# A new order of the steps on five engines, and seventeen filling matmuls for twelve, in a gated cross-attention and expert block

**Profile.** One profiled execution on the slowest core, in us unless ns is written; L12 is line 12 of the kernel. 1 busy time (PEld: TensorE's weight loads), 2 busy tenths in 40 slices (PEclk: granted clock), 3 DMA queues, 4 the chain that ended last, 5 costly groups with the idle time before them and its releaser, 6 DMA issues.

```text
span 136.5 us, 2682 instructions; the slowest of 8 cores (132.8 to 136.5 us)
## 1 busy us (share of the span) xinstructions
PE 127.3 (93%) x942; PEld 108.8 (80%) x944; DVE 99.4 (73%) x253; ACT 69.1 (51%) x152; POOL 67.6 (50%) x82
## 2 busy tenths in 40 slices
PE   6977989889999999999999999999999999999992
PEld 2444656779788889889888878898988999999991
DVE  2477998959588999879355497998739546576693
ACT  4348587865776764893124653356413252314430
POOL 4436745979139922540049987449257553420000
PEclk9999999856999999999999999999999999999998
DMA  4899677910074998000058804996300000020002
GB/s 104 227 304 236 152 243 178 289 44 2 8 248 169 388 321 323 16 2 9 20 135 110 197 5 91 167 180 234 140 0 0 0 2 0 5 79 0 0 0 77
DMA packets 7789, 16.05 MB, mean 118 GB/s; under 512 B 1152, under 2 KB 3424, under 8 KB 7776
## 3 DMA queue, kind: packets, MB, share of 16 engines
q1 hardware_dynamic: 7488, 15.34, 41.0%
q10 hardware_dynamic: 288, 0.54, 1.2%
HBM read 15.32 MB, written 0.56 MB: 116 GB/s over the span
## 4 chain that ended last, share of the span: by engine, by line
PE 64%; DVE 13%; DMA 9%; issue 4%; POOL 4%; ACT 3%; SPq 0%; DVEq 0%; POOLq 0%; ACTq 0%
PE ffn_ps L1037 12%; PE ffn_ps L1038 11%; PE ffn_ps L1039 11%; PE att_ps L1037 7%; PE att_ps L1039 7%; PE att_ps L1038 7%; DMA resid<-in_x 4%; DMA spread<-combine_rows 3%; DVE scores L854 3%; PE att_ps L1076 2%; DMA combine_rows<-combine_t 2%; POOL act L587 2%; POOL wd_lo L595 2%; PE att_ps L1104 1%; ACT k_block L656 1%
## 5 line engine op out<-in xcount | busy, mean ns | idle before, releaser
L587 POOL TENSOR_TENSOR act<-act,spread 128x512 f32<-128x512 f32 (+1 forms) x20 | 23.1, 1162 | 28.3 <-DVE act L957 17.8
L1037 PE MATMUL ffn_ps<-x2t_hi,w_hi 128*128 128x256 f32 (+1 forms) x86 | 28.6, 332 | 0.7 <-DVE x2t_lo L899 0.6
L1038 PE MATMUL ffn_ps<-x2t_lo,w_hi 128*128 128x256 f32 (+1 forms) x86 | 28.0, 325 | 0.0
L1039 PE MATMUL ffn_ps<-x2t_hi,wgu_lo 128*128 128x256 f32 (+1 forms) x86 | 27.9, 325 | 0.0
L421 DVE TENSOR_TENSOR h_lo<-act,h_hi 128x512 fp32r<-128x512 f32 (+1 forms) x20 | 16.0, 814 | 10.3 <-ACT h_hi L768 10.3
L768 ACT ACTIVATE h_hi<-act 128x512 fp32r<-128x512 f32 (+2 forms) x22 | 11.1, 524 | 20.4 <-POOL act L587 19.4
L595 POOL TENSOR_TENSOR wd_lo<-raw,w_hi 128x256 fp32r<-128x256 f32 (+1 forms) x22 | 19.0, 880 | 0.0
L1037 PEld LDWEIGHTS ffn_ps<-x2t_hi,w_hi 128*128 128x128 f32 x86 | 17.2, 200 | 2.2 <-issue 1.2
L733 ACT ACTIVATE w_hi<-raw 128x768 fp32r<-128x768 f32 x21 | 17.1, 840 | 2.6 <-PE att_ps L1039 2.6
L757 ACT ACTIVATE act<-ffn_ps 128x256 f32<-128x256 f32 (+2 forms) x24 | 10.8, 450 | 14.9 <-PE ffn_ps L1039 9.8
L1039 PEld LDWEIGHTS ffn_ps<-x2t_hi,wgu_lo 128*128 128x128 f32 x86 | 17.3, 201 | 1.0
(11 more groups left out here) (147 smaller groups left out, 275.2 us busy)
## 6 DMA issues: line engine op xcount, KB each, us to landing
raw<-in_weights SPq DMA_DIRECT2D x21, 384.0 KB, 7.8
spread<-combine_rows SPq DMA_DIRECT2D x7, 512.0 KB, 7.9
k_block<-in_keys SPq DMA_DIRECT2D x8, 128.0 KB, 4.3
v_raw<-in_values ACTq DMA_DIRECT2D x2, 264.0 KB, 4.5
v_raw<-in_values SPq DMA_DIRECT2D x2, 264.0 KB, 4.2
resid<-in_x SPq DMA_DIRECT2D x4, 128.0 KB, 7.0
spread<-combine_rows SPq DMA_DIRECT2D x2, 256.0 KB, 4.2
out<-resid SPq DMA_DIRECT2D x4, 128.0 KB, 1.7
```

What stands on the lines that cost most here:

```text
L587: nc.gpsimd.tensor_tensor(values, values, weight, ALU.mult).then_inc(weighted, 1)
L1037: nc.tensor.matmul(out_ap, a_hi, b_hi, start=first, stop=False, skip_group_check=True)
L1038: nc.tensor.matmul(out_ap, a_hi, b_lo, start=False, stop=False, skip_group_check=True)
L1039: return nc.tensor.matmul(out_ap, a_lo, b_hi, start=False, stop=last, skip_group_check=True)
```

**Starting point.**

| what | value |
|---|---|
| time before, median of 3 runs | 137.46 us (136.82 to 137.93) |
| the profiled execution's own time | 138.16 us |
| its span, the slowest core (core 0) | 136.5 us |
| spans of cores 0 to 7 | 136.5, 135.6, 133.6, 132.8, 132.8, 134.0, 135.6, 134.9 us |
| mean granted TensorE clock of cores 0 to 7 | 0.972, 0.985, 1.000, 1.000, 1.000, 0.999, 0.986, 1.000 |
| TensorE busy (PE) | 127.3 us, 93% of the span |
| VectorE busy (DVE) | 99.4 us, 73% |
| ScalarE busy (ACT) | 69.1 us, 51% |
| GpSimd busy (POOL) | 67.6 us, 50% |
| chain that ended last, by engine | PE 64%, DVE 13%, DMA 9%, issue 4%, POOL 4%, ACT 3% |
| the twelve filling matmuls behind pair 1's `project` | 23.98 us, together 1.54 us |
| first matmul behind them (`gate_up:0`) | 26.09 us |

**Computes.**

```python
def reference(x, ctx_2048, g_xattn, g_ffn, ...):
    x = x + tanh(g_xattn[0]) * mha(layernorm(x), ctx_2048, ctx_2048)   # 16 heads, causal
    h = layernorm(x)
    probs = softmax(h @ w_router)
    topk_w, topk_ids = top_k(probs, 4)
    combine = sum(one_hot(topk_ids, 16) * (topk_w / sum(topk_w))[..., None], axis=1)
    act = silu(einsum('th,ehf->tef', h, w_gate)) * einsum('th,ehf->tef', h, w_up)
    moe_out = einsum('tef,efh->th', act * combine[:, :, None], w_down)
    shared = (silu(h @ w_sh_gate) * (h @ w_sh_up)) @ w_sh_down
    return x + tanh(g_ffn[0]) * (moe_out + sigmoid(h @ w_sh_expert_gate) * shared)
```

**Change tried.** It puts the steps of all five engines in a new order and raises the filling matmuls of 128 columns behind pair 1's `project` from 12 to 17. No step is added or dropped, and no function changes. TensorE now takes `keys:1` ahead of `queries:1`, `project:0` and `route:0` around `queries:2` and ahead of `score:2`, and `weigh:0` ahead of `gate_up:0`. VectorE takes `keys:0` ahead of `norm1:1`, `hidden_in:0` ahead of `weights:1`, and `choose:0 mask0:2 combine:0` ahead of `hidden_in:1`, where `mask1:2 choose:0` stood ahead of it. ScalarE takes `keys:1` ahead of `query_copy:1`, `center1:2` behind `hidden_in:0`, and `route_exp:0` ahead of `hidden_in:1`. The later part of the tables is in a new order too.

```diff
     "PE":
-        "keys:0 queries:0 score:0 queries:1 keys:1 score:1 turn0:0 turn1:0 value0:0 value1:0 turn0:1 turn1:1 "
-        "value0:1 value1:1 queries:2 project:0 score:2 route:0 project:1 gate_up:0 weigh:0 route:1 gate_up:1 "
-        "gate_up:2 weigh:1 turn0:2 turn1:2 value0:2 value1:2 queries:3 gate_up:3 down:0 score:3 down:1 "
-        "project:2 gate_up:4 route:2 down:2 gate_up:5 gate_up:6 weigh:2 turn0:3 down:3 turn1:3 value0:3 "
-        "value1:3 gate_up:7 gate_up:8 gate_up:9 project:3 down:4 down:5 route:3 gate_up:10 down:6 down:7 "
-        "weigh:3 down:8 down:9 gate_up:11 gate_up:12 gate_up:13 gate_up:14 down:10 down:11 down:12 gate_up:15 "
...
+        "keys:0 queries:0 score:0 keys:1 queries:1 score:1 turn0:0 turn1:0 value0:0 value1:0 turn0:1 turn1:1 "
+        "value0:1 value1:1 project:0 queries:2 route:0 score:2 project:1 weigh:0 gate_up:0 route:1 gate_up:1 "
+        "gate_up:2 weigh:1 turn0:2 turn1:2 queries:3 value0:2 value1:2 gate_up:3 gate_up:4 down:0 score:3 "
+        "down:1 project:2 down:2 down:3 route:2 gate_up:5 gate_up:6 weigh:2 turn0:3 turn1:3 value0:3 value1:3 "
+        "gate_up:7 gate_up:8 gate_up:9 project:3 down:4 down:5 route:3 gate_up:10 down:6 down:7 weigh:3 "
+        "down:8 gate_up:11 gate_up:12 gate_up:13 down:9 gate_up:14 down:10 down:11 down:12 down:13 gate_up:15 "
...
     "SP":
-        "load_keys:2 load_values:2 load_values:3 weights:4 weights:5 load_keys:3 weights:6 weights:7 "
-        "weights:8 combine:0 weights:9 weights:10 spread:0 spread:1 weights:11 weights:12 weights:13 "
...
+        "load_keys:2 load_values:2 weights:4 weights:5 weights:6 load_keys:3 weights:7 weights:8 weights:9 "
+        "combine:0 load_values:3 spread:0 weights:10 weights:11 weights:12 weights:13 weights:14 weights:15 "
...
     "Pool":
-        "pack:0 root1:1 shift0:0 shift1:0 shift0:1 pack:1 shift1:1 root1:2 root2:0 root1:3 root2:1 weights:0 "
-        "weights:1 pack:2 shift1:2 shift0:2 weights:2 weights:3 pack:3 weights:4 weights:5 root2:2 weights:6 "
-        "weights:7 hidden_in:2 shift0:3 shift1:3 weights:8 weights:9 root2:3 weigh:6 hidden_in:3 weigh:7 "
...
+        "root1:1 shift0:0 shift1:0 pack:0 shift0:1 shift1:1 pack:1 root2:0 root1:2 root1:3 root2:1 pack:2 "
+        "weights:0 weights:1 shift0:2 shift1:2 weights:2 weights:3 weights:4 weights:5 weights:6 root2:2 "
+        "pack:3 weights:7 weights:8 hidden_in:2 shift0:3 shift1:3 weights:9 weigh:6 root2:3 hidden_in:3 "
...
     "ACT":
-        "flatten:0 keys:0 query_copy:0 flatten:1 query_copy:1 keys:1 exp0:0 gates:0 weights:0 exp1:0 "
-        "turned0:0 turned1:0 exp0:1 exp1:1 turned0:1 turned1:1 center1:2 weights:1 center2:0 query_copy:2 "
-        "hidden_in:0 center2:1 weights:2 hidden_in:1 route_exp:0 weights:3 weights:4 divide:0 center1:3 "
-        "weigh:0 weights:5 exp1:2 route_exp:1 exp0:2 tanh:0 tanh:1 divide:1 tanh:2 weigh:1 turned0:2 "
...
+        "flatten:0 keys:0 query_copy:0 flatten:1 gates:0 keys:1 query_copy:1 exp0:0 weights:0 exp1:0 "
+        "turned0:0 weights:1 turned1:0 exp0:1 exp1:1 turned0:1 turned1:1 weights:2 center2:0 hidden_in:0 "
+        "center1:2 query_copy:2 center2:1 route_exp:0 hidden_in:1 weights:3 divide:0 weights:4 weigh:0 "
+        "center1:3 weights:5 exp0:2 tanh:0 route_exp:1 exp1:2 divide:1 tanh:1 tanh:2 weigh:1 hi:0 turned0:2 "
...
     "DVE":
-        "norm1:0 center1:0 norm1:1 keys:0 center1:1 mask0:0 mask1:0 mask0:1 mask1:1 norm1:2 norm1:3 scale0:0 "
-        "scale1:0 center1:2 residual:0 scale0:1 scale1:1 center2:0 residual:1 weights:1 center1:3 hidden_in:0 "
-        "gates:0 center2:1 mask1:2 choose:0 hidden_in:1 combine:0 mask0:2 weights:2 choose:1 weights:4 "
-        "combine:1 gated:0 gated:1 gated:2 scale0:2 lo:0 scale1:2 lo:1 residual:2 lo:2 weights:5 center2:2 "
-        "mask0:3 mask1:3 gated:3 choose:2 lo:3 combine:2 gated:4 gated:5 weights:7 weights:8 lo:4 lo:5 "
...
+        "norm1:0 center1:0 keys:0 norm1:1 mask0:0 center1:1 mask1:0 mask0:1 mask1:1 scale0:0 norm1:2 scale1:0 "
+        "gates:0 residual:0 norm1:3 center2:0 scale0:1 scale1:1 center1:2 center1:3 residual:1 hidden_in:0 "
+        "weights:1 center2:1 choose:0 mask0:2 combine:0 hidden_in:1 mask1:2 weights:2 choose:1 weights:4 "
+        "combine:1 gated:0 gated:1 lo:0 gated:2 weights:5 scale0:2 lo:1 scale1:2 lo:2 residual:2 gated:3 "
+        "center2:2 mask0:3 lo:3 mask1:3 choose:2 gated:4 combine:2 gated:5 weights:7 weights:8 lo:4 lo:5 "
...
@@ -120,7 +121,7 @@
 WARM = {"start": 9, "keys": (0, 4), "queries": (2, 0), "score": (0, 1), "turn1": (0, 1), "value1": (0, 5),
-        "turn0": (3, 2), "project": (5, 12)}
+        "turn0": (3, 2), "project": (5, 17)}
```

**Effect.** Change in run time: -0.85%.

Measured: 137.04 us (20 runs), against 137.93 us for the kernel before in the same comparison; the ratio is 0.9915, with a 95% interval of 0.9887 to 0.9943. So the change is faster by 0.85%, which is small but clear of the noise. The profiled execution took 135.79 us, and its slowest core, core 5, 134.1 us.

A forecast was written before the change was run, and what follows sets the result against it. TensorE was taken as the limit from about 30 us. At full clock -0.7 + 0.4 - 0.3 = -0.6 us, plus 0.5 us for the clock: 137.5 - 0.6 - 0.5 = 136.4 us, range 134.6 to 138.6.

The forecast's parts named there:

- TensorE is the limit from about 30 us on: From about 30 us TensorE is never idle beyond a few tenths; no product is removed, so gains lie earlier or in clock.
- The start: First 30 us: copying the first pair's keys before the second pair's norm gains 0.7 of TensorE's 0.9 us wait.
- VectorE's four maskings follow in one line: At the start, VectorE's four maskings run one after another, the ground for counting 0.7 of 0.9 us as gained.
- The middle: First gate product moves back about 0.8 us, second routing's 0.4 us wait for its copy goes; net +0.4 us.
- The five fills cost nothing: Five added fills, 0.55 us, fall into a TensorE wait that was 0.6 us and gets longer, so count nothing.
- Later waits shrink by 0.3 us: TensorE's later waits, about 1 us in all, may shrink by 0.3 us.
- The clock: More filling shortens or avoids TensorE's fall to 1.2 GHz after 25.5 to 26.1 us: 0.5 us on the median, most 1.6.
- The strongest way to the other side: Third pair's queries delay the middle 1.5 us, longer wait after fills drops more cores' clocks: 139 us; chance of slower 0.24.

**Why the prediction was right in its time and wrong in two terms.**

The main cause of the measured gain is TensorE's clock. In the kernel before, 81 of 264 cores fell to 1.2 GHz for some microseconds (a mean granted clock below 0.992), in the kernel after 3 of 136; over all runs it is 32% and 6%. As the kernel's time is that of its slowest core, and one fallen core in eight is enough, 29 runs of 33 were set by such a core before and 1 of 17 after. The mean slowest core went from 136.2 to 134.9 us, 1.3 us less. Among the cores at full clock alone it went from 135.3 to 134.9, so 0.4 us is left for everything else, and 0.9 us is the clock. This split is rough, as the spans of the kernel before are from another session than those of the kernel after. In a further session the kernel before had 25% of its cores fallen, 136.1 us for the slowest core and 134.9 at full clock, and by these the clock is all of the gain (1.2 us). If there is a rest, its likeliest source is a late load, which no run isolates: with the norm first, the keys wait for the second pair's rows, and on a core where VectorE waited 1.8 us for these (the old order with 17 fills) TensorE waited 2.65 us for the keys and the core took 135.5 us without such a fall. From the second norm to the second scores it takes 5.27 us with the norm first in the old order, and 4.24 in the kernel after (11.35 - 7.11 on core 4). Two small parts of the change together give the result without the rest: the old order with only the first pair's keys moved ahead of the second pair's norm and 17 fills for 12 took 135.43 us (ratio 0.986, 0.9802 to 0.9918), with no fall on 48 cores. Each of the two alone left 22 to 23% of the cores fallen (the keys 30% over all runs, against 32% before), with ratios of 0.9962 for the keys (0.9926 to 0.9998) and 0.9971 for the fills (0.9934 to 1.0008).

The forecast was 136.4 us, within 134.6 to 138.6; measured 137.04, from a before of 137.93 where it started from 137.46. It forecast 1.1 us less and got 0.9 by the medians, 1.2 by the ratio. Its steps, one by one:

- *TensorE is the limit from about 30 us on, so the sum lies ahead of that and in the clock.* Held. From the second pair's combine transpose to the end a core at full clock took 101.4 us before (128.8 - 27.4) and 101.5 after.
- *The start: the keys no longer wait for the second pair's norm, 0.7 of 0.9 us gained.* This failed. The first scores came 0.69 us sooner after the first norm, but the second scores only 0.23 (7.10 to 6.87). The step that failed is "VectorE's four maskings follow in one line": they do not; the third starts only when the second pair's scores are there, and those wait for ScalarE. The same swap alone in the old order moved the second scores by 0.04 us. Undone in the new order it cost 0.69 us, since there the second pair's centering had been put behind the first mask. So the other moves in the new start lose 0.46 us, and the swap pays for them. What the swap is worth when the second load is late, up to 0.84 us in the old order, I did not see.
- *The middle: the gate product moves back 0.8, the copy's wait of 0.4 goes, net +0.4.* Held in its net size. The gate product came 0.88 us later, and from the second scores to the second routing it took 16.78 us before and 17.17 after. What kept the loss small is the combine transpose ahead of the gate product: with those two exchanged again in the new order the second combine transpose came 1.2 us later, and no gain is left to be seen (ratio 0.9981, 0.9935 to 1.0026). The two terms of this step were each too small, though: counted from the second scores the gate product came 1.1 us later (15.67 for 14.56), and 0.7 of that was regained by the second routing. That their difference came out right is luck.
- *The five fills cost nothing.* Held. In the old order with 17 fills the gate product started as early as with 12, and the wait of 0.6 us was filled.
- *Later waits shrink by 0.3 us.* This failed on a core at full clock (101.4 against 101.5 us). In the profiled execution of before two cores, one of them a fallen one, waited 1.1 and 0.5 us for the low part of a hidden chunk, and after the longest such wait was 0.3; this may be a part of the 0.4 us too. It was not isolated.
- *The clock: 0.5 us on the median, at most 1.6.* Right in kind, too small: 0.9 us, or 1.2 by the further session. I took it as an event on the slowest core of one execution. The count shows that it set the time of 29 runs in 33.
- *The strongest way to the other side, 139 us: the third pair's queries, now ahead of the first pair's routing, hold up the middle, and a longer wait behind the fills drops the clock.* The queries did wait 0.7 us for their normed rows, yet the first routing came sooner after the first norm (18.06 us for 18.68), and with 17 fills the last wait was 0.3 us and the clock stayed.

The misses have opposite signs. At full clock the forecast was 0.6 us less, and the cores shown took 0.2 more (128.8 to 129.0), so start and later waits were 0.8 us too good. The clock was at least 0.4 us too small, and up to 0.4 us (late loads, if they are the rest) was not in the sum. That the time came out near is in part luck.

Why the clock falls is shown only in part. In the profiled execution of before, core 0 was at half clock from about 26.5 to 33.4 us and core 6 from 25.9 to 29.3, both behind the same wait of 0.57 us as cores 3 and 4, which did not fall; core 1 fell from about 8.7 to 12.1, in the start. TensorE's first gate product behind that wait, on core 6, which fell, and on core 3, which did not:

```profile
25.83 0.49 PE L1037 MATMUL ffn_ps<-x2t_hi,w_hi 128*128 128x256 f32 x1 [0.58 <-DVE x2t_lo L899]
```

```profile
25.66 0.36 PE L1037 MATMUL ffn_ps<-x2t_hi,w_hi 128*128 128x256 f32 x1 [0.58 <-DVE x2t_lo L899]
```

So there are two places, and such a wait does not make a fall certain. That each small edit alone did little and both together did all fits this: the keys shorten a wait in the start, the fills one in the middle. The fit is rough. If each edit fully mended one place, the shares that each leaves alone should add up to the 31% of before, and they add up to 45%. And with the keys first alone a core still fell in the start, from about 8.4 to 11.8 us; it and core 1 of before had waited for late values ahead of that (1.3 and 0.6 us), a wait that neither edit touches. In the new order 12 fills in place of 17 brought the falls from 2% back to 10% of the cores, and the norm ahead of the keys to 14%. Where the falls of the unprofiled runs lie was not seen, so the split by place is an inference. Against the plainest form of it stands one run: with the gate product first again, TensorE waited 0.62 us behind the fills in place of 0.30, and then 0.45 and 0.43 us more, and only 1 of 72 cores fell. So the length of the wait behind the fills does not decide it alone, and what does stays open.

The Trainium skill, page "TensorE: Matmul & The Clock Gate", Part 1, says that throttled is the default state and activity releases it, with 1.2 and 2.4 GHz as the two levels. The traces agree: the granted clock is 0.50 in a stretch that lies wholly in a fall (28 to 30 us on core 0 before) and 1.00 in one outside (24 to 26 us), and the falls seen came behind waits. The same part says that the monitor runs free and does not reset when a kernel starts, so that the same kernel can meet it in another phase. No run here varies that phase; it would fit that of cores with equal waits some fell and some did not.

**What to carry to other kernels.**

On several cores the time is that of the slowest, so count rare events over all cores and runs: a fall of the clock on one core in three sets nearly every run, and one profile hides that. Filling matmuls that end just where the next real one can start cost nothing, but here they brought little alone: the fills or the swap by itself brought 0.3 to 0.4%, hardly clear of noise, and the two together 1.4. And undo a large reordering in parts before it is kept: here one swap and a number gave at least as much as all of it, and a term that is free in one order (the norm ahead of the keys, 0.04 us) costs 0.69 us in another.

**What the runs showed that was not expected.**

- A core's first rows let VectorE begin between 3.7 and 5.6 us in the profiled executions, whatever the kernel, and with the norm first a late second load moved the first scores by up to 1.9 us more (5.49 us after the first norm for 3.59, on one core in the old order with 17 fills). This spread among the cores is as large as all that the order was meant to save.
- A fall seen in a trace lasted 3.4 us (four of them), or 6.8 (core 0 before), and cost 1.3 us at the second routing for 3.4 us of half clock (core 6 before, 25.15 for 23.88).
- All eight cores ran dense products from 40 to 120 us with TensorE busy for 98 to 99% of the time and a granted clock of 1.00 in the profiled execution of the kernel after.
